# One decoder layer of gated delta rule and mixtures of experts: every engine gets its own order of the round

## The chip, the cores and the metric

The kernel runs on one core of one Trainium2 chip. The metric is the device time in microseconds from one launch, the median of several runs. The core's engines are TensorE (PE; its weight loads are PEld), VectorE (DVE), ScalarE (ACT), GpSimd (POOL) and SyncE (SP), which here only issues transfers. Each engine works through its own list of instructions in order and waits on semaphores that other engines raise.

## The reference

An input x of 4 sequences with 256 tokens of 256 features goes through three layers, each followed by a layer norm. The second and third are mixtures of experts, which the change doesn't touch. The first is a gated delta rule with 16 key heads and 32 value heads of 128 features:

```python
qkv = x @ Wqkv;  z = x @ Wz;  a = x @ Wa;  b = x @ Wb
q, k, v = split(silu(causal_conv(qkv, conv_w, taps=4)))    # not across sequences
q, k = l2norm(q) / sqrt(128), l2norm(k)                    # each for two value heads
g, beta = -exp(A_log) * softplus(a + dt_bias), sigmoid(b)
def step(S, q_t, k_t, v_t, g_t, b_t):                      # from S = 0 in each sequence
    S = S * exp(g_t)
    delta = (v_t - k_t @ S) * b_t
    S = S + outer(k_t, delta)
    return S, q_t @ S
y = o * silu(z)
y = y * rsqrt(mean(y * y) + 1e-6) * norm_w
x = layernorm(x + y @ Wout)
```

## The kernel before

The recurrence is computed in chunks of 128 tokens: a sequence has two chunks, and the two value heads of a key head are done together. A round of the head loop is one key head i of 16, with four "sets", one for each sequence b. For a set, a triangular matrix is inverted by doubling blocks over seven levels, and the result gives the outputs.

Each set goes through a chain of 23 steps (STEPS, L36): T0; for the levels 1 to 6 the pair AT and TZ; then W0, AW, CO for the first chunk, X, the same three for the second, then O, YT and SS. A step is a few matmuls into the set's PSUM bank PS[b], and an instruction of another engine that takes the bank out again: VectorE for T0 (L770), AT (L778), AW (L783), CO (L788), X (L794) and O (L801); ScalarE for TZ (L597, L601), W0 (L605) and YT (L611). The next step's matmuls wait for that. GpSimd has the other half of T0 (L480), the square of y (L485) and its inverse root (L494).

Beside the chains there are 36 "jobs" in a round, each in a few stages on different engines (STAGES, L45). C (8 of them: k, q and two v, by half of the tokens) is the projection (L846), the convolution's first tap on ScalarE (L527), three taps on VectorE (L761) and a silu (L543). N (4) is the norm of k and q: a square on GpSimd (L435), a sum by TensorE (L870), logarithm and exponential on ScalarE (L551, L554), a product on GpSimd (L439). K0 and K1 (4 each) are the decayed products of keys and queries: masks (L462), exponentials (L588, L589), products (L883), decays (L741), for K1 a unit diagonal (L473) and a float16 copy (L573). V (4) transposes v (L890) and copies it twice (L568, L576). Z (4) is the gate's projection (L876) with its silu (L561). O (8) is the output projection (L897), added to acc by VectorE (L730). The jobs share a ring of four PSUM banks PJ in the order in which TensorE comes to them.

The order of the work is written out by hand in slots. A round has 28 (ALL), set b starts its chain at slot STARTS[b], a step per slot, and every job has a slot for its first stage (SLOTS), its others following by the lags in STAGES. Some jobs are done a round ahead (C, N and set 0's K0, K1, V) and six O jobs a round behind. `walk` (L272) gives every engine the same slots; within a slot an engine takes the chain steps of the four sets first and then the stages due there:

```python
for slot in range(ALL + (TAIL + 5 if part == "last" else 1)):
    for b, start in enumerate(STARTS):
        at = slot - start
        if 0 <= at < len(STEPS) and (slot < ALL or part == "last"):
            each_set(STEPS[at], b, i, part)
...
    for to, n, name, engine in table:
        if to == slot and engine == me:
            stage(jobs[n], name, *bank(turn[n], i), i + ahead[n])
```

A start-up (`walk_first`) does the jobs of the first head; round 0 and the last, 15, are written out on their own and rounds 1 to 14 are a loop. SyncE loads the weights of the next round (`head`, L390): wA and cw behind the silu of all four C, wO behind the last O projection, Gb behind the masks, wZ behind the last Z. ScalarE's exponential and logarithm are in one table of functions and silu in another; `ln_exp` (L513) asks for the first where it isn't loaded (the loads of L516), and those at L543 and L561 are put in ahead of a silu.

Of the kernel before, what the change touches and what calls it, by code (L numbers as in the profile page):

```python
# [8 lines left out]
P = 128  # L9
B, S, D = 4, 256, 256  # L10
# [65 lines left out]


def arrange(jobs, slots, end):


    table = sorted((min(slot + lag, end), n, k, name, engine) for n, (job, slot) in enumerate(zip(jobs, slots))
                   for k, (name, engine, lag) in enumerate(STAGES[job[0]]))
    turn = [n for _, n, _, _, engine in table if engine == "pe"]
    return [(slot, n, name, engine) for slot, n, _, name, engine in table], {n: k for k, n in enumerate(turn)}
# [35 lines left out]
def build(nc, x, ids, ctx_in, cu, Wqkv, Wz, Wa, Wb, conv_w, A_log, dt_bias, norm_w, Wout,  # L120
# [5 lines left out]
    with stack:  # L126
# [98 lines left out]
        wA_in, wZ_in, wO_in, cw_in, Gb_in = sem("wA_in"), sem("wZ_in"), sem("wO_in"), sem("cw_in"), sem("Gb_in")  # L225
# [6 lines left out]
        gm_done, e_done, r_done = two("gm_done"), two("e_done"), two("r_done")  # L232
        diag_done, ah_done = two("diag_done"), two("ah_done")
# [10 lines left out]
        RING = len(BODY) // NJB  # L244
# [5 lines left out]
        TAIL = max(STARTS) + len(STEPS) - ALL  # L250
# [4 lines left out]
        TABLES = {}  # L255
        for part in ("first", "loop", "last"):
            kept = [(j, ahead, slot) for (j, ahead), slot in zip(BODY, SLOTS, strict=True)
                    if not (ahead < 0 and part == "first" or ahead > 0 and part == "last")]
            if part == "last":
                kept += [(j, 0, slot + ALL) for (j, ahead), slot in zip(BODY, SLOTS) if ahead < 0]  # L260
            jobs_ = [j for j, _, _ in kept]
            table_, turn_ = arrange(jobs_, [slot for _, _, slot in kept], ALL + (TAIL + 4 if part == "last" else 0))
            base = len(FIRST_TURN) - (0 if part == "first" else BEHIND)
            TABLES[part] = (jobs_, [ahead for _, ahead, _ in kept], table_, {n: k + base for n, k in turn_.items()})

        def place(job, part, whose=0):


            jobs, ahead, _, turn = TABLES[part]
            return turn[next(n for n, j in enumerate(jobs) if j == job and ahead[n] == whose)]  # L270

        def walk(i, part, me, each_set, stage):  # L272

            jobs, ahead, table, turn = TABLES[part]
            for slot in range(ALL + (TAIL + 5 if part == "last" else 1)):
                for b, start in enumerate(STARTS):
                    at = slot - start
                    if 0 <= at < len(STEPS) and (slot < ALL or part == "last"):
                        each_set(STEPS[at], b, i, part)
                    elif 0 <= at + ALL < len(STEPS) and part != "first" and slot < ALL:  # L280
                        each_set(STEPS[at + ALL], b, i - 1, "loop")
                for to, n, name, engine in table:
                    if to == slot and engine == me:
                        stage(jobs[n], name, *bank(turn[n], i), i + ahead[n])
# [51 lines left out]
        with nc.Block() as block:  # L336
            @block.sync
            def _(sp):
# [6 lines left out]
                def load_A(i):  # L345
                    v = lambda a: a.rearrange("(k p) n -> p k n", p=P)
                    q_cols = Wqkv[:, ds(i * P, P)]
                    k_cols = Wqkv[:, ds(i * P + HK * P, P)]
                    v_cols = Wqkv[:, ds(i * 2 * P + 2 * HK * P, 2 * P)]
                    sp.dma_start(wA[:, :, 0, :], v(k_cols)).then_inc(wA_in, 16)  # L350
                    sp.dma_start(wA[:, :, 1, :], v(q_cols)).then_inc(wA_in, 16)
                    sp.dma_start(wA[:, :, 2:4, :].rearrange("p k a n -> p k (a n)"), v(v_cols)).then_inc(wA_in, 16)
                    sp.dma_start(cw[:, 0, :], conv_w[ds(i * P + HK * P, P), :]).then_inc(cw_in, 16)
# [1060 lines left out]
```

## Time and profile before

| | |
|---|---|
| median of 3 runs (lowest to highest) | 1789.22 us (1787.53 to 1789.93) |
| the profiled execution: its time, its span | 1782.42 us, 1780.6 us |
| instructions | 29769 |
| busy over the whole span: TensorE, VectorE, ScalarE, GpSimd | 1396.9, 1032.5, 1127.1, 577.0 us |
| mean granted clock of TensorE, as a share of 2.4 GHz | 0.92 |

The span goes from the first to the last instruction of the profiled execution. Busy time is the time in which an engine executes an instruction; a wait is not busy. A granted clock of 0.5 is 1.2 GHz, one of 1 is 2.4 GHz, and a figure between is a mean over time at either. A busy TensorE is not one at its peak, as its matmuls overlap and their ends are modelled.

### The profile page before, as it was taken

Reading aid. Unit: us, or ns where it says so; the run is one execution under the profiler, and the core shown is the slowest. Engines: PE = TensorE matmul, PEld = TensorE weight load, DVE = VectorE, ACT = ScalarE, POOL = GpSimd, SP = SyncE. Lnnn points to the kernel's source line nnn. Section 1 sums busy time; section 2 is a strip of 40 time slices with the busy share of each in tenths; the row PEclk is TensorE's granted clock in tenths of the full one; section 3 lists DMA queues with packets and bytes.
Section 4 is the critical chain, followed back from the end, with each engine's and each line's share of the span. In section 5 each row is a group of like instructions: output and inputs, shape, how many; then the busy total and the mean of one; then the engine's idle time right before and its main releaser. Section 6 shows DMA issues by size and latency. Waiting matters only on the chain. (4 is left out here: it accounts for less than half of the span.)

```text
span 1780.6 us, 29769 instructions
## 1 busy us (share of the span) xinstructions
PE 1396.9 (78%) x10092; PEld 1011.0 (57%) x10092; DVE 1032.5 (58%) x2157; ACT 1127.1 (63%) x1879; POOL 577.0 (32%) x686
## 2 busy tenths in 40 slices
PE   4577787778787788777777777887778788598997
PEld 2245555555555555555555555555555557477886
DVE  6456555666656565666656565665566656545334
ACT  2486777777767776777686767777777775223121
POOL 2333333333333333333333333333333333101110
PEclk8789998999989988998999899999999999898999
DMA  2100010101010101010000000001000000200110
GB/s 72 38 24 19 9 40 0 47 0 47 0 39 8 35 12 29 18 29 18 29 18 29 18 29 18 29 18 29 18 27 20 13 22 7 55 6 13 53 35 30
DMA packets 47858, 44.73 MB, mean 25 GB/s; under 512 B 13744, under 2 KB 43440, under 8 KB 47824
## 3 DMA queue, kind: packets, MB, share of 16 engines
q1 hardware_dynamic: 46848, 44.20, 8.4%
q8 instruction: 19, 0.31, 0.1%
q10 hardware_dynamic: 976, 0.10, 0.0%
q14 instruction: 15, 0.12, 0.0%
HBM read 43.11 MB, written 1.18 MB: 25 GB/s over the span
## 5 line engine op out<-in xcount | busy, mean ns | idle before, releaser
L761 DVE SCALAR_TENSOR_TENSOR cv<-PJ,cw,cv 128x510 f32<-128x510 f32 (+2 forms) x384 | 284.1, 741 | 21.3 <-ACT cv L527 15.1
L846 PE MATMUL PJ<-xT,wA 128*128 128x512 f32 x512 | 294.7, 706 | 2.1 <-DVE cv L761 1.2
L778 DVE TENSOR_TENSOR Zn<-PS,lev 128x256 f16<-128x256 f32 x384 | 159.6, 419 | 131.7 <-PE PS L921 130.1
L597 ACT CAST both<-PS 128x512 f16<-128x512 f32 x320 | 186.5, 583 | 77.1 <-PE PS L932 74.5
L921 PE MATMUL PS<-both,Ah 128*128 128x64 f16 x1536 | 114.0, 202 | 140.9 <-ACT both L597 140.0
L473 POOL TENSOR_SCALAR_AFFINE_SELECT AP<-AP 128x256 f32<-128x256 f32 x128 | 49.6, 409 | 531.5 <-DVE AP L741 531.4
L921 PEld LDWEIGHTS PS<-both,Ah 128*128 128x128 f16 x1536 | 84.0, 103 | 197.8 <-ACT both L597 183.0
L741 DVE TENSOR_TENSOR AP<-PJ,Ex 128x512 f32<-128x512 f32 (+1 forms) x256 | 135.3, 550 | 73.6 <-ACT Ex L589 55.5
L730 DVE SCALAR_TENSOR_TENSOR acc<-PJ,rs,acc 128x256 f32<-128x256 f32 x256 | 118.6, 478 | 100.5 <-PE PJ L897 98.5
L516 ACT ACT_TABLE_LOAD x123 | 157.8, 1283 | 2.2
L846 PEld LDWEIGHTS PJ<-xT,wA 128*128 128x128 f32 x512 | 108.5, 229 | 89.2 <-issue 83.6
L527 ACT ACTIVATE cv<-PJ,cw 128x512 f32<-128x512 f32 x128 | 87.9, 687 | 111.4 <-PE PJ L846 106.1
L897 PE MATMUL PJ<-wO,yT 128*128 128x256 f32 x512 | 152.2, 424 | 0.9 <-ACT yT L611 0.9
L439 POOL TENSOR_TENSOR KQ<-KQ,ln 128x512 f32<-128x512 f32 x64 | 81.2, 1269 | 214.7 <-ACT ln L554 214.6
L930 PE MATMUL PS<-Zn,both 128*128 128x64 f16 x1280 | 128.6, 202 | 27.4 <-DVE Zn L778 24.1
L932 PE MATMUL PS<-both,Zn 128*128 128x64 f16 x1536 | 147.1, 201 | 0.1
L883 PE MATMUL PJ<-KQ 128*128 128x512 f32 (+1 forms) x256 | 118.7, 548 | 21.2 <-DVE cv L761 20.3
L930 PEld LDWEIGHTS PS<-Zn,both 128*128 128x128 f16 x1280 | 100.6, 103 | 46.4 <-DVE Zn L778 31.3
L932 PEld LDWEIGHTS PS<-both,Zn 128*128 128x128 f16 x1536 | 112.8, 104 | 24.1 <-issue 21.7
L876 PE MATMUL PJ<-wZ,xT 128*128 128x256 f32 x512 | 124.8, 387 | 0.0
L1125 ACT ACTIVATE sg<-PJ 128x512 f32<-128x512 f32 x48 | 28.7, 598 | 142.8 <-PE PS L1335 113.0
L783 DVE TENSOR_TENSOR rr<-R,PS 128x256 f16<-128x256 f32 x128 | 53.5, 418 | 99.5 <-PE PS L949 98.1
(173 smaller groups left out, 3175.6 us busy)
## 6 DMA issues: line engine op xcount, KB each, us to landing
Gb<-g_rows SPq DMA_DIRECT2D x32, 512.0 KB, 5.0
wA<-in_L_attn_Wqkv SPq DMA_DIRECT2D x32, 128.0 KB, 2.3
wA<-in_L_attn_Wqkv SPq DMA_DIRECT2D x16, 256.0 KB, 2.9
wZ<-in_L_attn_Wz SPq DMA_DIRECT2D x16, 256.0 KB, 2.7
wO<-in_L_attn_Wout SPq DMA_DIRECT2D x16, 256.0 KB, 2.7
wg<-in_L_ffn_Wg SPq DMA_DIRECT2D x8, 256.0 KB, 3.3
wu<-in_L_ffn_Wu SPq DMA_DIRECT2D x8, 256.0 KB, 3.7
wd<-in_L_ffn_Wd SPq DMA_DIRECT2D x8, 256.0 KB, 2.8
```

Source lines behind the costliest of these rows:

```text
L516: nc.scalar.preload_act_table_set(LN_EXP)
L597: nc.scalar.copy(new_columns(both[b], st[1]), PS[b][:, :].rearrange("p (x b w) -> p x b w", x=2, w=1 << st[1])).then_inc(act_step[b], 1)
L741: last = nc.vector.tensor_tensor(to[t][:, h, :, :], PJ[r][:, 0:2 * width].rearrange("p (a t) -> p a t", a=2), Ex[s][:, h:h + 1, of:of + wi ...
L761: nc.vector.scalar_tensor_tensor(cv[hf][:, :, s:S], src, cw[:, t, TAPS - 1 - s:TAPS - s], cv[hf][:, :, s:S], ALU.mult, ALU.add).then_inc(p ...
L778: nc.vector.tensor_tensor(parted(Zn[:, b, n - 1, :, :], n, 0), packed(PS[b][:, 0:4 * H], n), mask.to_broadcast((P, 4, H >> n, 1 << n)), AL ...
L846: last = nc.tensor.matmul(PJ[r][:, :], wA[:, k, t, :], xT[:, k, hf * HALF:(hf + 1) * HALF], start=(k == 0), stop=(k == KT - 1))
L876: last = nc.tensor.matmul(PJ[r][:, n_ * 2 * P:(n_ + 1) * 2 * P], xT[:, k, tok:tok + P], wZ[:, k, :], start=(k == 0), stop=(k == KT - 1))
L883: nc.tensor.matmul(PJ[r][:, 0:2 * width].rearrange("p (a t) -> p a t", a=2), KQ[:, 0, j0:j0 + P], KQ[:, :, j0:j0 + width], start=True, sto ...
L897: last = nc.tensor.matmul(PJ[r][:, h * D:(h + 1) * D], yT[:, h, tok:tok + P], wO[:, h, :], start=True, stop=True)
L921: last = nc.tensor.matmul(packed(low, n)[:, u], Ah[b][:, h, c, :], parted(Tn[b], n, 0)[:, u], start=True, stop=True)
L930: nc.tensor.matmul(packed(low, n)[:, u], Tt[b][:, u, :], parted(Zn[:, b, n - 1, :, :], n, 0)[:, u], start=True, stop=True)
L932: last = nc.tensor.matmul(packed(high, n)[:, u], Zn[:, b, n - 1, u, :], parted(Tt[b], n, 1)[:, u], start=True, stop=True)
```

## The change

The slots go. JOBS and CHAIN hold, for each engine by itself, the place of each stage and each chain step in that engine's order of the round: TensorE has places 0 to 135, ScalarE 0 to 79, VectorE 0 to 107, GpSimd 0 to 27. A number of 140 (ALL) or more is the same place in the round after. The second field of a job says how many rounds ahead it is done (1), or that it is a round behind (-1); all eight O and two of the Z are behind now. The numbers of a job follow its stages in STAGES, for TensorE those named product, sum, transpose or project, for ScalarE tap0, silu, rsqrt, exp, float16, half, full, and so on.

A projection of C or Z is two stages, so that other work can stand between its halves (for C the two halves of the contraction, for Z the two blocks of 128 tokens), and the exponentials of K0 are two, one for each value head. The waits that the slots had made needless are written out (on readers of a tile in the round before). wA has a semaphore for each of its four parts, each part is loaded with its taps cw once its own silu of the round is done, and SyncE's order in a round is wA's parts 0, 2, 3, 1, then wZ and Gb, then wO, which waits for the first add of every output. Rounds 0 and 1 and the last are written out, and the loop is 2 to 14. `part_of` makes each engine's list.

```diff
-ALL = 28
-STARTS = [0, 7, 14, 21]
+ALL = 140
+JOBS = [
+    (("C", 0, 0), 1, [6, 11, 3, 10, 12, 13, 12]),
+    (("C", 0, 1), 1, [73, 77, 41, 61, 62, 64, 49]),
+    (("C", 1, 0), 1, [22, 27, 15, 21, 22, 24, 21]),
+    (("C", 1, 1), 1, [94, 97, 52, 73, 74, 76, 63]),
+    (("C", 2, 0), 1, [43, 47, 22, 34, 35, 36, 30]),
+    (("C", 2, 1), 1, [114, 118, 66, 91, 92, 93, 73]),
+    (("C", 3, 0), 1, [53, 57, 31, 43, 44, 45, 42]),
+    (("C", 3, 1), 1, [130, 132, 75, 103, 104, 105, 79]),
+    (("N", 0, 0), 1, [6, 35, 18, 13]),
+    (("N", 0, 1), 1, [19, 104, 59, 24]),
+    (("N", 1, 0), 1, [10, 61, 37, 20]),
+    (("N", 1, 1), 1, [23, 129, 74, 27]),
+    (("K0", 0, 0), 1, [17, 51, 57, 106, 80, 85]),
+    (("K0", 1, 0), 0, [0, 0, 2, 0, 5, 7]),
+    (("K0", 2, 0), 0, [3, 8, 19, 40, 29, 32]),
+    (("K0", 3, 0), 0, [12, 33, 36, 72, 54, 56]),
+    (("K1", 0, 0), 1, [131, 101, 26, 78]),
+    (("K1", 1, 0), 0, [1, 8, 4, 9]),
+    (("K1", 2, 0), 0, [41, 33, 9, 28]),
+    (("K1", 3, 0), 0, [67, 57, 16, 45]),
+    (("V", 0, 0), 1, [121, 67, 70]),
+    (("V", 1, 0), 0, [48, 26, 29]),
+    (("V", 2, 0), 0, [93, 53, 56]),
+    (("V", 3, 0), 0, [107, 60, 65]),
+    (("Z", 0, 0), 0, [82, 84, 47]),
+    (("Z", 1, 0), 0, [62, 68, 38]),
+    (("Z", 2, 0), -1, [7, 17, 14]),
+    (("Z", 3, 0), -1, [21, 26, 16]),
+    (("O", 0, 0), -1, [32, 19, 23]),
+    (("O", 0, 1), -1, [58, 48, 49]),
+    (("O", 1, 0), -1, [52, 37, 40]),
+    (("O", 1, 1), -1, [88, 69, 72]),
+    (("O", 2, 0), -1, [111, 87, 89]),
+    (("O", 2, 1), -1, [127, 97, 100]),
+    (("O", 3, 0), -1, [99, 75, 77]),
+    (("O", 3, 1), -1, [124, 95, 96]),
+]
+CHAIN = {
+    "pe": [
+        [4, 10, 14, 19, 23, 30, 34, 37, 42, 46, 51, 54, 60, 65, 70, 76, 80, 85, 90, 95, 101, 122],
+        [28, 38, 49, 55, 64, 71, 74, 79, 83, 86, 91, 96, 100, 102, 109, 113, 117, 123, 126, 134, 142, 155],
+        [63, 69, 75, 81, 87, 92, 98, 103, 108, 112, 116, 120, 125, 135, 143, 148, 153, 158, 164, 171, 176, 185],
+        [89, 105, 110, 115, 119, 128, 133, 145, 149, 152, 156, 160, 165, 169, 173, 179, 184, 190, 196, 199, 206, 218],
+    ],
+    "act": [
+        [4, 10, 17, 20, 25, 32, 35, 46, 71],
+        [23, 34, 39, 44, 50, 55, 58, 68, 146],
+        [40, 48, 54, 61, 64, 72, 77, 147, 167],
+        [62, 69, 76, 141, 145, 151, 153, 164, 183],
+    ],
+    "dve": [
+        [0, 3, 9, 17, 25, 31, 38, 53, 55, 59, 67, 70, 82, 94],
+        [16, 28, 42, 51, 58, 63, 71, 81, 84, 88, 99, 102, 106, 155],
+        [47, 52, 60, 68, 78, 83, 90, 107, 142, 146, 154, 158, 166, 186],
+        [66, 79, 86, 98, 141, 144, 151, 160, 167, 170, 179, 181, 190, 205],
+    ],
+    "pool": [
+        [2, 25, 141],
+        [8, 145, 147],
+        [15, 151, 154],
+        [22, 158, 161],
+    ],
+}
+LOADS = [("A", 0, 0), ("A", 2, 1), ("A", 3, 2), ("A", 1, 3), ("G", 0, 5), ("Z", 0, 144), ("O", 0, 146)]
...
 STAGES = {
-    "C": [("project", "pe", 0), ("tap0", "act", 0), ("tap1", "dve", 1), ("tap2", "dve", 1), ("tap3", "dve", 2),
+    "C": [("project0", "pe", 0), ("project1", "pe", 0), ("tap0", "act", 0), ("tap1", "dve", 1), ("tap2", "dve", 1), ("tap3", "dve", 2),
           ("silu", "act", 3)],
     "N": [("square", "pool", 0), ("sum", "pe", 1), ("rsqrt", "act", 1), ("scale", "pool", 2)],
-    "Z": [("project", "pe", 0), ("silu", "act", 0)],
-    "K0": [("mask", "pool", 0), ("exp", "act", 1), ("product", "pe", 2), ("decay0", "dve", 2), ("decay1", "dve", 3)],
+    "Z": [("project0", "pe", 0), ("project1", "pe", 0), ("silu", "act", 0)],
+    "K0": [("mask", "pool", 0), ("exp0", "act", 1), ("exp1", "act", 1), ("product", "pe", 2), ("decay0", "dve", 2), ("decay1", "dve", 3)],
     "K1": [("product", "pe", 0), ("decay", "dve", 1), ("diagonal", "pool", 1), ("float16", "act", 2)],
     "V": [("transpose", "pe", 0), ("half", "act", 0), ("full", "act", 1)],
     "O": [("project", "pe", 1), ("add0", "dve", 1), ("add1", "dve", 2)],
...
+ENDS = {"pe": [st for st in STEPS if st != "SS"],
+        "act": [st for st in STEPS if st[0] in ("TZ", "W0") or st == "YT"],
+        "dve": [st for st in STEPS if st in ("T0", "O", "SS") or st[0] in ("AT", "AW", "CO", "X")],
+        "pool": ["T0", "O", "SS"]}
...
-BODY = ([(j, -1) for j in O_JOBS[2:]] + [(j, 0) for j in PREPARE[1] + PREPARE[2] + PREPARE[3] + Z_JOBS]
-        + [(("C", t, half), 1) for half in range(2) for t in range(4)]
-        + [(("N", t, half), 1) for half in range(2) for t in range(2)]
-        + [(j, 1) for j in PREPARE[0]] + [(j, 0) for j in O_JOBS[:2]])
-BEHIND = sum(ahead < 0 for _, ahead in BODY)
-SLOTS = ([2, 3, 9, 10, 16, 17] + [0, 4, 6] + [6, 11, 13] + [13, 18, 20] + [7, 14, 21, 27]
-         + [3, 6, 9, 12, 17, 20, 23, 26] + [7, 10, 22, 25] + [20, 25, 27] + [22, 23])
...
+        def part_of(part, me):
+            found = [(slot % ALL, (st, b), -(slot // ALL)) for b in range(B)
+                     for st, slot in zip(ENDS[me], CHAIN[me][b], strict=True)]
+            for n, (job, ahead, slots) in enumerate(JOBS):
+                for (name, engine, _), slot in zip(STAGES[job[0]], slots, strict=True):
+                    if engine == me and not (ahead > 0 and part == "last"):
+                        found.append((slot, (n, name), ahead))
+            if part == "first":
+                found = [(slot, what, ahead) for slot, what, ahead in found if ahead >= 0]
+            if part == "last":
+                found += [(slot + ALL, what, 0) for slot, what, ahead in found if ahead < 0]
+            return sorted(found, key=lambda f: f[0])
...
+            for slot, what, ahead in part_of(part, me):
+                if isinstance(what[0], int):
+                    n, name = what
+                    turn = TURN[part][n, slot // ALL]
+                    stage(JOBS[n][0], name, *bank(turn, i), i + ahead)
+                else:
+                    each_set(*what, i + ahead, (part, slot // ALL, i))
...
+        def rounds(engine, me, each_set, stage, fresh=None):
+            walk(0, "first", me, each_set, stage)
+            walk(1, "loop", me, each_set, stage)
+            with engine.Fori(2, HK - 1) as i:
+                if fresh:
+                    fresh()
+                walk(i, "loop", me, each_set, stage)
+            walk(HK - 1, "last", me, each_set, stage)
...
+                def load_A(i, t):
+                    at = {0: ds(i * P + HK * P, P), 1: ds(i * P, P)}.get(t) or ds(i * 2 * P + (2 * HK + t - 2) * P, P)
+                    sp.dma_start(wA[:, :, t, :], Wqkv[:, at].rearrange("(k p) n -> p k n", p=P)).then_inc(wA_in[t], 16)
+                    sp.dma_start(cw[:, t, :], conv_w[at, :]).then_inc(wA_in[t], 16)
...
+                def load(kind, t, i, part, body):
+                    if kind == "A":
+                        for r in range(2):
+                            sp.wait_ge(mix_done[r], i * 4 + t + 1)
+                        apart(sp)
+                        load_A(i + 1, t)
+                    elif kind == "G":
+                        for s in range(2):
+                            sp.wait_ge(gm_done[s], (i + 1) * 2)
+                        apart(sp)
+                        load_G(i + 1)
+                    elif kind == "Z":
+                        r, m = bank(max(turn for (n, late), turn in TURN[part].items() if JOBS[n][0][0] == "Z"
+                                        and JOBS[n][1] == Z_LAST and not late), body)
+                        sp.wait_ge(pj_full[r], m + 1)
+                        apart(sp)
+                        load_Z(i + 1)
+                    else:
+                        for b in range(B):
+                            sp.wait_ge(acc_chain[b], (i + 1) * 2)
+                        apart(sp)
+                        load_O(i + 1)
+                def loads(i, part):
+                    for kind, t, slot in sorted(LOADS, key=lambda a: a[2] % ALL):
+                        if slot < ALL and part != "last" or slot >= ALL and part != "first":
+                            load(kind, t, i - slot // ALL, part, i)
...
-                                pool.wait_ge(norm_done[hf], i * 2 + t)
+                                pool.wait_ge(rn_done[hf], i * 2 + t)
...
+                        for b in range(2 * hf, 2 * hf + 2):
+                            if not first(i):
+                                act.wait_ge(diag_done[b] if t < 2 else r_done[b], i * 2 if t < 2 else i)
...
-                        decays(t, i)
+                        decays(t, i, [int(name[3])])
...
+                        pe.wait_ge(wA_in[t], i * 32 + 32)
+                        k = int(name[-1])
+                        last = nc.tensor.matmul(PJ[r][:, :], wA[:, k, t, :], xT[:, k, hf * HALF:(hf + 1) * HALF],
+                                                start=(k == 0), stop=(k == KT - 1))
+                        if k == KT - 1:
+                            last.then_inc(pj_full[r], 1)
```

## Rows read from the trace of the kernel before

**Rows 1.** Stretches: from:to, length, busy us of five engines, clock, DMA, GB/s.

```profile
72.00:163.00 91.00, 67.81 (x452) 42.23 (x453) 43.59 (x85) 63.80 (x106) 31.15 (x37) 0.81 0.05 15
347.00:1271.00 924.00, 729.23 (x5680) 513.57 (x5677) 561.29 (x1160) 674.09 (x1119) 338.00 (x410) 0.92 0.08 23
1457.00:1545.00 88.00, 66.32 (x642) 55.00 (x640) 51.67 (x120) 39.53 (x79) 27.31 (x36) 0.96 0.02 4
1545.00:1780.60 235.60, 212.16 (x944) 178.10 (x944) 107.49 (x266) 55.70 (x93) 25.27 (x20) 0.94 0.12 36
```

**Rows 2.** SyncE's issues in order of time: start us, us, what.

```profile
163.01 0.40 SPq L350 DMA_DIRECT2D wA<-in_L_attn_Wqkv  x1
...
864.94 0.38 SPq L366 DMA_DIRECT2D wO<-in_L_attn_Wout  x1
...
1363.33 0.38 SPq L350 DMA_DIRECT2D wA<-in_L_attn_Wqkv  x1
```

**Rows 3.** Waits of TensorE, 347 to 1271 us: us in total, times, longest.

```profile
PE PS L921 <- ACT both L597: 88.2, 46, 3.1
PE PS L912 <- ACT Ah L574: 25.8, 20, 2.6
...
PE PS L949 <- ACT W L605: 14.5, 20, 1.4
PE PJ L870 <- DVE cv L761: 13.7, 10, 1.4
PE PJ L883 <- DVE cv L761: 13.2, 10, 1.5
```

**Rows 4.** Groups of ScalarE, 347 to 1271 us: count, busy us, mean ns, idle before.

```profile
L516 ACT ACT_TABLE_LOAD x80 | 102.6, 1283 | 1.4
L543 ACT ACT_TABLE_LOAD x50 | 64.2, 1283 | 0.9
L527 ACT ACTIVATE cv<-PJ,cw 128x512 f32<-128x512 f32 x80 | 55.0, 687 | 70.0 <-PE PJ L846 66.8
...
L561 ACT ACT_TABLE_LOAD x30 | 38.5, 1283 | 0.5
```

**Rows 5.** All engines in order of time, 829 us on: start, us, [idle before].

```profile
827.89 1.28 ACT L516 ACT_TABLE_LOAD   x1
...
829.18 0.51 ACT L588 ACTIVATE Ex<-gm,bcur 128x256 f32<-128x256 f32 x1
...
830.69 1.28 ACT L561 ACT_TABLE_LOAD   x1
...
831.98 0.60 ACT L561 ACTIVATE sz<-PJ 128x512 f32<-128x512 f32 x1
832.48 0.58 ACT L597 CAST both<-PS 128x512 f16<-128x512 f32 x1
...
833.11 0.29 PE L921 MATMUL PS<-both,Ah 128*128 128x64 f16 x4 [3.12 <-ACT both L597]
...
833.44 0.42 DVE L778 TENSOR_TENSOR Zn<-PS,lev 128x256 f16<-128x256 f32 x1 [1.40 <-PE PS L921]
```

**Rows 6.** TensorE in order of time, at 786 and at 834 us.

```profile
786.54 0.29 PE L921 MATMUL PS<-both,Ah 128*128 128x64 f16 x4 [1.56 <-ACT both L597]
...
786.91 1.96 PE L846 MATMUL PJ<-xT,wA 128*128 128x512 f32 x4
...
834.00 3.58 PE L846 MATMUL PJ<-xT,wA 128*128 128x512 f32 x4
```

**Rows 7.** VectorE in order of time: the taps of the projection at 786.91.

```profile
791.45 1.52 DVE L761 SCALAR_TENSOR_TENSOR cv<-PJ,cw,cv 128x510 f32<-128x510 f32 x2
...
794.83 0.73 DVE L761 SCALAR_TENSOR_TENSOR cv<-PJ,cw,cv 128x506 f32<-128x506 f32 x1
```

**Rows 8.** Transfers: issues, KB each, median us from issue to landing.

```profile
wA<-in_L_attn_Wqkv SPq DMA_DIRECT2D x32, 128.0 KB, 2.3
```

More of the change, by code:

```diff
@@ L82, in arrange @@
                    for k, (name, engine, lag) in enumerate(STAGES[job[0]]))
-    turn = [n for _, n, _, _, engine in table if engine == "pe"]
+    turn = [n for _, n, _, name, engine in table if engine == "pe" and name == first_pe(jobs[n])]
     return [(slot, n, name, engine) for slot, n, _, name, engine in table], {n: k for k, n in enumerate(turn)}
@@ L243, in build @@
         LN_EXP = "natural_log_exp_and_others"
-        RING = len(BODY) // NJB
+        RING = len(JOBS) // NJB
         def bank(number, i):
             return number % NJB, number // NJB + i * RING
-        TAIL = max(STARTS) + len(STEPS) - ALL
         FIRST_TABLE, FIRST_TURN = arrange(FIRST, FIRST_SLOTS, 100)
-        TABLES = {}
-        for part in ("first", "loop", "last"):
[L257 to L262, printed above, removed]
+        def part_of(part, me):
[10 more added lines that the diff above has]
+            return sorted(found, key=lambda f: f[0])
@@ L263, in build @@
+        TURN = {}
+        for part in ("first", "loop", "last"):
             base = len(FIRST_TURN) - (0 if part == "first" else BEHIND)
[L264 to L270, printed above, removed]
+            own_jobs = [(what[0], slot // ALL) for slot, what, _ in part_of(part, "pe")
+                        if isinstance(what[0], int) and what[1] == first_pe(JOBS[what[0]][0])]
+            TURN[part] = {n: k + base for k, n in enumerate(own_jobs)}
@@ L272, in walk @@
         def walk(i, part, me, each_set, stage):
[L274 to L284, printed above, removed]
+            for slot, what, ahead in part_of(part, me):
[5 more added lines that the diff above has]
+                    each_set(*what, i + ahead, (part, slot // ALL, i))
@@ new lines, in z_silu @@
+        def z_silu(b, at):
+            part, late, body = at
+            n = next(n for n, (job, _, _) in enumerate(JOBS) if job == ("Z", b, 0))
+            r, m = bank(TURN[part][n, late], body)
+            return pj_free[r], m + 1
+        def rounds(engine, me, each_set, stage, fresh=None):
[6 more added lines that the diff above has]
+            walk(HK - 1, "last", me, each_set, stage)
@@ L406, in _ @@
-                head(0, "first")
-                with sp.Fori(1, HK - 1) as i:
-                    head(i, "loop")
-                next_O(HK - 1, "last")
+                def load(kind, t, i, part, body):
[20 more added lines that the diff above has]
+                        load_O(i + 1)
@@ L497, in _ @@
                 walk_first("pool", stage)
-                walk(0, "first", "pool", step, stage)
-                with pool.Fori(1, HK - 1) as i:
-                    walk(i, "loop", "pool", step, stage)
-                walk(HK - 1, "last", "pool", step, stage)
+                rounds(pool, "pool", step, stage)
             @block.scalar
@@ L588, in decays @@
+                    for h in heads:
                         nc.scalar.activation(Ex[s][:, h, 0:S], gm[s][:, h, 0:S], ACT.Exp, bias=bcur[:, 2 * b, h:h + 1])
@@ L615, in _ @@
                 walk_first("act", stage)
-                walk(0, "first", "act", step, stage)
-                with act.Fori(1, HK - 1) as i:
-                    table[0] = None
-                    walk(i, "loop", "act", step, stage)
-                walk(HK - 1, "last", "act", step, stage)
+                rounds(act, "act", step, stage, lambda: table.__setitem__(0, None))
             @block.vector
@@ L812, in heads @@
                     walk_first("dve", mine)
-                    walk(0, "first", "dve", step, mine)
-                    with dve.Fori(1, HK - 1) as i:
-                        walk(i, "loop", "dve", step, mine)
-                    walk(HK - 1, "last", "dve", step, mine)
+                    rounds(dve, "dve", step, mine)
                 unbroken = dve.value_load(flag[0:1, 0:1], min_val=0, max_val=1)
@@ L978, in _ @@
                 walk_first("pe", stage)
-                walk(0, "first", "pe", step, stage)
-                with pe.Fori(1, HK - 1) as i:
-                    walk(i, "loop", "pe", step, stage)
-                walk(HK - 1, "last", "pe", step, stage)
+                rounds(pe, "pe", step, stage)
         attention.close()
```

134 lines of the change are left out of this document (62 added, 72 removed).

## The prediction, made before the changed kernel was run

> **What bounds the kernel now.** I read busy time and granted clock by stage first [rows 1], then the issues of SyncE, which recur once in a round and so give its length [rows 2], then what TensorE waited for [rows 3], the groups of ScalarE [rows 4], and last one stretch in order of time in which such a wait is seen whole [rows 5, 6].
>
> The profiled execution took 1782.4 us, its span 1780.6, where [rows 1] end. The load of wA recurs from 163.01 to 1363.33 us in 13 steps [rows 2], so a round of the head loop takes 92.3 us. The start-up takes 72 us, round 0 91 us, rounds 1 to 14 92.3 us each, the last round with its tail 88 us and the expert layers 235.6 us [rows 1]. The change touches the rounds alone.
>
> In the ten rounds from 347 to 1271 us TensorE is busy for 72.9 us of a round, ScalarE 67.4, VectorE 56.1, GpSimd 33.8, at a granted clock of 0.92 [rows 1]. No engine is full: TensorE, the busiest, stands idle for 19.5 us (92.4 less 72.9). Of that, 12.9 us are waits for ScalarE's copies: 88.2, 25.8 and 14.5 us in ten rounds [rows 3]. The other 6.6 us are waits for VectorE, 2.7 of them for a PSUM bank that the convolution's last tap gives back (13.7 and 13.2) [rows 3].
>
> Why ScalarE is late shows in [rows 5]. At 827.89 it loads a table, runs exponentials, loads again at 830.69, runs a gate's silu, and only at 832.48 makes the copy that a chain of set steps needs. TensorE had been idle for 3.12 us. Then the clock has halved: the four matmuls of a projection at 834.00 take 3.58 us where they took 1.96 at 786.91 [rows 6]. So a long hold-up in ScalarE's queue is paid twice. The slots cause it: in a slot every engine takes the chain steps first and then all stages due there, and a whole exponential stage with its table switches is one lump, wherever the chains stand.
>
> **The change, part by part.**
> *Table loads.* A round has now (80+50+30)/10 = 16 loads of 1.283 us [rows 4]. In ScalarE's new order the functions come as exp (slots 0, 2, 8), silu (12, 14, 16), exp (18, 19), silu (21, 30), exp (33, 36, 37), silu (38 to 49), exp (51, 57, 59), silu (63, 73), exp (74), silu (79): 10 switches. Six loads less are 7.7 us of ScalarE's work: 67.4 falls to 59.7. In [rows 5] the exponential starts 0.01 us after its load, so a switch costs 1.29 us. The Trainium skill (ScalarE: Activation LUTs, section What ACT_TABLE_LOAD costs) gives about 2.66 us for a switch, a drain included; by it six switches would be 16 us and ScalarE's load 51.4, and the third rival below 1543. No such drain stands in [rows 5], so the row decides.
>
> *Own order.* Nothing is computed more or less: 136 TensorE stages, 80 of ScalarE, 108 of VectorE and 28 of GpSimd in a round, at today's durations. What can change is waiting. Is there time enough for the chains? One level costs 0.29 us for AT, 0.42 for the mask, 0.58 for the copy [rows 5]; AT and TZ together are started within 0.37 us [rows 6], so TZ with its end takes at most 0.66. With four hand-overs near 0.05 (833.06 to 833.11) a level is at most 2.2 us. In TensorE's new order the AT steps of set 0 stand at 10, 19, 30, 37, 46 and 54, seven at the least apart. At 72 us a slot is on average 0.53 us, so a level gets 3.7 us or more. The chains don't bind; stalls of in-order queues can.
>
> *Split projections.* Each half is the same matmuls, so the split costs nothing by itself; it lets chain steps in between. What it can cost: a bank is taken at the first half and freed by tap 3. Now that is 786.91 to 795.56, 8.65 us [rows 6, 7]. A bank is wanted again four jobs later; tightest is C(3,1) at TensorE's slot 130, whose bank is wanted at slot 6 of the next round: 12 slots, 6.4 us. Bare work is 1.96 + 0.69 + 1.52 + 0.73 = 4.9 us [rows 4, 6, 7]. So from nothing to 2.2 us a round; I take nothing beyond the 2.7 us of bank waits that stay in the sum.
>
> *Split exponentials.* The same passes: nothing by itself. The longest lump stays about as long: slots 78, 79 and 0 hold two loads, a silu and two passes of an exponential, 2.57 + 0.50 + 0.75 = 3.8 us [rows 5]. But the copy behind it, set 3's TZ4 at slot 1, belongs to matmuls at TensorE's slot 9, 4.8 us into the round, and TZ3 is copied ahead of the lump (slot 76). The lump lies where no copy is due. If that cover failed, such a lump would cost TensorE 3.1 us as at 833.11.
>
> *Loads by SyncE.* Eight issues for wA and cw in place of six, 0.38 us each [rows 2], on a queue that waits most of the round: nothing. But wA's first part now stands behind wO, which waits for every output add (below).
>
> *Extra waits.* Those of ScalarE on old readers are for steps most of a round earlier: nothing. GpSimd's orders hold 33.8 us of work, half of the new round: nothing.
>
> *Sum.* I take the waits for ScalarE away and keep the other 6.6 us. Between none and all of the 12.9, none is nearest, since ScalarE gets lighter and copies now stand ahead of its lumps. With no stall near 3 us the clock should stay up: at 0.92, (1 - 0.92)/0.5 = 16% of 92.3, 14.8 us, ran at half clock; at full clock that work takes 7.4 less. TensorE then needs 72.9 - 7.4 = 65.5 us, and the round 65.5 + 6.6 = 72.1 us, above ScalarE's 59.7 and VectorE's 56.1. Saved: 14 x (92.3 - 72.1) + (91.0 - 72.1) = 301.7 us; the last round with its tail I leave at 88, as its chains run with little else to hide behind before and after. 1782.4 - 301.7 = 1480.7 us. The profiled run is 0.4% under the median of 1789.22; in terms of the median, 1486 us.
>
> **Rivals.**
> *No stall at all* (TensorE full): 65.5 us a round, 1782.4 - 400.7 = 1382. For: every level has 1.7 times its need. Against: the 6.6 us of waits for VectorE have no cause that the change removes.
> *The clock stays at 0.92*: TensorE keeps its 72.9 us, the round is 79.5, the time 1782.4 - 190.7 = 1592. For: many gaps near 1 us stay, as TensorE hands work to two engines at every step. The Trainium skill (TensorE: Matmul & The Clock Gate, section A second HAM failure mode: psum-queue depth-cycling) says that short idles while cycling through PSUM banks can keep the clock swinging without one long stall. Against: the slow projection follows a gap of 3.12 us, the fast one comes right behind a gap of 1.56 us [rows 5, 6].
> *Only the table loads are won*, new in-order waits taking the place of the old: 92.3 - 7.7 = 84.6 us a round, 1782.4 - 114.2 = 1668. For: each engine's order is fixed, so one late stage holds all behind it. Against: the room in the chains above.
> *Slower, by SyncE's queue*: wA's first part, for TensorE's slot 6 of 136, stands behind wO's wait for the add at VectorE's slot 97 of 108. From 0.898 of one round to 1.044 is 0.146 round: 10.5 us at 72.1, 13.5 at 92.3. It must hold two issues (0.76 [rows 2]), the landing (2.3 [rows 8]) and VectorE's lag behind its even place. Above a lag of 7.4 us the round grows past 72.1; above 10.4 it is over 92.3 and the kernel slower, TensorE standing at slot 6 with set 3's TZ4 and set 0's first level queued behind. Each further us of lag is 1/0.146 = 6.8 us a round: 11.4 us would give about 1782.4 + 15 x 6.8 = 1884. Against: VectorE has 16 us idle in a round of 72 in which to catch up. For: wO now goes out at 864.94, before wA and not blocked by it [rows 2], so no row prices this wait.
> That the change doesn't do what it says can't be: the table fixes the order of the instructions.
>
> **How the numbers follow.** Forecast (68 to 78 us a round, about 1420 to 1570 us) 0.60; no stall 0.12; the clock stays 0.10; only the loads 0.09; no difference 0.03; slower 0.06. About 0.2%, 3.6 us, can be told from no change. Faster 0.91, same 0.03, slower 0.06. The range goes from 1390 (66 us a round) to 1650 (83 us): it leaves out about a third of the first rival, most of the third, and the last two, 0.2 in all.
>
> **What would show it.** wA's loads recur near 72 us; 10 table loads a round; TensorE's waits for copies down from 12.9 to under 3 us a round; a granted clock of 0.97 or more; waits for VectorE near 6.6 us. Wrong if a load of wA ends TensorE's wait, if the clock stays at 0.92, or if copies still hold TensorE for 5 us or more.

## The result, and the profile after

The changed kernel takes 1343.89 us, the median of 4 runs (1341.22 to 1346.54), beside 1788.38 us (1785.83 to 1789.93, 4 runs) for the kernel before: a ratio of 0.7516, with a 95% interval from 0.7493 to 0.7538. The profiled execution took 1341.34 us, its span 1339.5. That is faster, as forecast, but 142 us below the forecast of 1486 and below the range, which began at 1390.

Four stretches of the changed kernel answer to [rows 1] (from:to, length, busy us of TensorE, its weight loads, VectorE, ScalarE and GpSimd, clock, DMA share, GB/s): round 0 with the first steps of round 1, ten rounds, the last round with its tail, the expert layers.

```profile
62.00:128.00 66.00, 54.10 (x403) 32.15 (x404) 39.72 (x77) 53.04 (x99) 32.07 (x38) 0.92 0.05 19
320.00:960.00 640.00, 640.00 (x5684) 481.10 (x5683) 557.81 (x1163) 590.12 (x1062) 336.59 (x410) 1.00 0.11 33
1030.00:1103.00 73.00, 64.10 (x652) 54.64 (x652) 52.23 (x121) 37.92 (x79) 27.10 (x36) 1.00 0.03 9
1103.00:1339.50 236.50, 211.90 (x944) 177.71 (x944) 107.53 (x266) 55.75 (x93) 25.29 (x20) 0.94 0.12 36
```

In the ten rounds TensorE is busy for 640.00 of 640 us at a clock of 1.00, where before it was busy for 729.23 of 924 at 0.92 [rows 1]. The view of its waits, which gave [rows 3], has no line at all for this stretch.

SyncE's issues answer to [rows 2] (start us, us, what):

```profile
447.55 0.38 SPq L439 DMA_DIRECT2D wO<-in_L_attn_Wout  x1
448.66 0.38 SPq L428 DMA_DIRECT2D wA<-in_L_attn_Wqkv  x1
...
511.49 0.38 SPq L439 DMA_DIRECT2D wO<-in_L_attn_Wout  x1
512.60 0.38 SPq L428 DMA_DIRECT2D wA<-in_L_attn_Wqkv  x1
```

The issues recur every 63.94 us: a round went from 92.3 to 63.94 us. wA's first part follows wO by 1.1 us.

Now the waiting has passed to the other engines. The two longest waits of ScalarE in the ten rounds (us in total, times, longest):

```profile
ACT both L685 <- PE PS L1018: 18.0, 40, 0.7
ACT cv L600 <- PE PJ L930: 10.7, 39, 0.4
```

Before, TensorE waited for the copy `both` [rows 3]; after, the copy waits for TensorE. ScalarE's table loads answer to [rows 4] (count, busy us, mean ns, idle before):

```profile
L589 ACT ACT_TABLE_LOAD x50 | 64.2, 1283 | 0.9
...
L619 ACT ACT_TABLE_LOAD x40 | 51.3, 1283 | 0.8
...
L639 ACT ACT_TABLE_LOAD x10 | 12.8, 1283 | 0.2
```

That is 10 loads a round in place of 16. A lump like the one that held TensorE up in [rows 5] is still there. Here is ScalarE in order of time in the changed kernel, and behind it TensorE at the end of the same stretch:

```profile
513.86 0.58 ACT L685 CAST both<-PS 128x512 f16<-128x512 f32 x1
...
515.34 1.28 ACT L619 ACT_TABLE_LOAD   x1
516.64 0.63 ACT L619 ACTIVATE VV<-cv 128x512 f32<-128x512 f32 x1
517.28 1.28 ACT L589 ACT_TABLE_LOAD   x1
518.58 0.51 ACT L675 ACTIVATE Ex<-gm,bcur 128x256 f32<-128x256 f32 x1
...
519.35 0.59 ACT L685 CAST both<-PS 128x512 f16<-128x512 f32 x1
```

```profile
517.00 1.10 PE L930 MATMUL PJ<-xT,wA 128*128 128x512 f32 x2
...
517.94 1.03 PE L961 MATMUL PJ<-wZ,xT 128*128 128x256 f32 x4
...
519.15 0.28 PE L1007 MATMUL PS<-both,Ah 128*128 128x64 f16 x4
519.27 1.10 PE L930 MATMUL PJ<-xT,wA 128*128 128x512 f32 x2
520.21 0.28 PE L1007 MATMUL PS<-both,Ah 128*128 128x64 f16 x4
```

From one copy to the next pass 5.5 us, two loads among them, and TensorE doesn't stop. By CHAIN, both copies are set 3's. Until the second is done (519.94), TensorE's order has half a projection, half a gate projection, a step of set 0 (519.15), which waits for VectorE and not for ScalarE, and the other half of the projection. The step of set 3 that needs the copy stands behind these, at 520.21. Before, a stretch of this kind cost TensorE 3.12 us and then the clock.

**Where the 441 us went.** The first step T0 of set 0 on GpSimd marks the rounds: it starts at 78.33, 162.37 and 1456.60 us before (rounds 0, 1 and 15) and at 79.22, 134.75 and 1030.29 after. So the start-up grew by 0.9 us, round 0 fell from 84.0 to 55.5, rounds 1 to 14 from 92.45 to 63.97 each (398.7 in all), the last round with its tail from 88.7 to 72.9, and the expert layers grew by about 1.0: 28.5 + 398.7 + 15.8 - 1.9 = 441.1 = 1780.6 - 1339.5. Part of what round 0 lost is only moved: two O and two Z jobs more than before are left to the round after it. That is about 5 us of TensorE, an estimate from the 0.87 us that half a gate projection takes until the next step starts (517.94 to 518.81), with as much for an O.

### The profile page after: what moved, and what is told of

The parts are those of the page before. It is cut to its first block and busy times, and to the rows that moved or that the text cites. A ratio compares the mean times of both kernels' runs of the same rounds, so it can differ in the third digit from the quotient of the medians.

```text
span 1339.5 us, 30321 instructions
## 1 busy us (share of the span) xinstructions
PE 1260.2 (94%) x10092; PEld 957.9 (72%) x10092; DVE 1026.6 (77%) x2157; ACT 997.3 (74%) x1789; POOL 575.1 (43%) x686
## 5 line engine op out<-in xcount | busy, mean ns | idle before, releaser
L930 PE MATMUL PJ<-xT,wA 128*128 128x512 f32 x512 | 273.2, 619 | 2.2 <-DVE cv L850 1.4
L513 POOL TENSOR_TENSOR sq<-KQ 128x512 f32<-128x512 f32 x64 | 66.6, 1041 | 171.0 <-ACT KQ L619 171.0
L961 PE MATMUL PJ<-wZ,xT 128*128 128x256 f32 x512 | 138.3, 392 | 0.0
L983 PE MATMUL PJ<-wO,yT 128*128 128x256 f32 x512 | 137.7, 392 | 0.0
L1018 PE MATMUL PS<-both,Zn 128*128 128x64 f16 x1536 | 133.4, 193 | 0.4 <-DVE Zn L867 0.4
L1016 PE MATMUL PS<-Zn,both 128*128 128x64 f16 x1280 | 115.8, 193 | 4.2 <-DVE Zn L867 2.4
L961 PEld LDWEIGHTS PJ<-wZ,xT 128*128 128x128 f32 x512 | 90.8, 190 | 21.3 <-issue 13.9
L930 PEld LDWEIGHTS PJ<-xT,wA 128*128 128x128 f32 x512 | 86.2, 193 | 27.5 <-issue 21.0
L1007 PE MATMUL PS<-both,Ah 128*128 128x64 f16 x1536 | 99.9, 193 | 4.4 <-ACT both L685 3.7
L969 PE MATMUL PJ<-KQ 128*128 128x512 f32 (+1 forms) x256 | 103.1, 505 | 0.9 <-POOL KQ L517 0.9
L589 ACT ACT_TABLE_LOAD x78 | 100.1, 1283 | 1.4
```

The lines of the kernel that those rows point to most:

```text
L930: last = nc.tensor.matmul(PJ[r][:, :], wA[:, k, t, :], xT[:, k, hf * HALF:(hf + 1) * HALF], start=(k == 0), stop=(k == KT - 1))
L961: last = nc.tensor.matmul(PJ[r][:, n_ * 2 * P:(n_ + 1) * 2 * P], xT[:, k, tok:tok + P], wZ[:, k, :], start=(k == 0), stop=(k == KT - 1))
L983: last = nc.tensor.matmul(PJ[r][:, h * D:(h + 1) * D], yT[:, h, tok:tok + P], wO[:, h, :], start=True, stop=True)
L1007: last = nc.tensor.matmul(packed(low, n)[:, u], Ah[b][:, h, c, :], parted(Tn[b], n, 0)[:, u], start=True, stop=True)
L1016: nc.tensor.matmul(packed(low, n)[:, u], Tt[b][:, u, :], parted(Zn[:, b, n - 1, :, :], n, 0)[:, u], start=True, stop=True)
L1018: last = nc.tensor.matmul(packed(high, n)[:, u], Zn[:, b, n - 1, u, :], parted(Tt[b], n, 1)[:, u], start=True, stop=True)
```

## The experiments

The theory: the gain is the order itself. While a copy is on its way, TensorE always has something else to do that is ready. The rivals: it is the finer waits and loads (a semaphore for each part of wA), the six table loads less, or the two splits. All were timed in three rounds against the kernel before; the ratios are to that, with a 95% interval, and the changed kernel stands at 0.7516.

**old_order.** The changed code, its splits, waits and semaphores included, with the order of the old slots in its tables:

```diff
-    (("O", 1, 0), -1, [52, 37, 40]),
+    (("O", 1, 0), -1, [14, 10, 14]),
...
-        [4, 10, 17, 20, 25, 32, 35, 46, 71],
+        [4, 8, 10, 21, 26, 30, 33, 45, 56],
...
-LOADS = [("A", 0, 0), ("A", 2, 1), ("A", 3, 2), ("A", 1, 3), ("G", 0, 5), ("Z", 0, 144), ("O", 0, 146)]
+LOADS = [("A", 0, 0), ("A", 1, 1), ("A", 2, 2), ("A", 3, 3), ("O", 0, 144), ("G", 0, 5), ("Z", 0, 6)]
```

> The changed kernel's code with the old order: the place numbers are worked out from the old slots, so that every engine has the order of instructions that it had before, halves side by side. Kept of the change are the finer loads and semaphores of wA and the waits written out, and SyncE's loads stand as before, but in the new code. Theory A (order): the old time, 1770 to 1800, with 16 table loads a round and 19 us of TensorE idle. Theory B, that the finer waits and loads carry a part: 1750 or less.

Measured: 1795.81 us, 1.0044 [1.0027, 1.0061]. Ten rounds of it, and TensorE's longest waits there:

```profile
347.00:1271.00 924.00, 724.13 (x5612) 507.42 (x5609) 556.17 (x1149) 664.31 (x1103) 332.44 (x405) 0.92 0.07 22
```

```profile
PE PS L1010 <- ACT both L688: 95.5, 50, 3.3
PE PS L1001 <- ACT Ah L660: 20.6, 19, 2.6
PE PS L1019 <- DVE Zn L870: 16.4, 14, 1.6
```

With the old order everything of before is back: the round, the clock of 0.92, the waits, those for VectorE too (67.8 us in these ten rounds). So the finer waits and loads of the new code win nothing by themselves; in the old order they cost 0.4%. The gain comes with the new order. The fewer table loads and the places of the split halves are parts of that order, and this run undoes them with the rest; the next ones take them singly.

**slots_no_loads.** The kernel before, its slots kept, with both silus as plain copies and all table loads of the rounds left out:

```diff
-                        nc.scalar.activation(dst, cv[hf][:, :, :].rearrange("p b t -> p (b t)"), ACT.Silu).then_inc(
+                        nc.scalar.activation(dst, cv[hf][:, :, :].rearrange("p b t -> p (b t)"), ACT.Copy).then_inc(
...
-                    table[0] = None
```

> The kernel before, slots untouched, with both silus replaced by plain copies, so that a round has no table load at all and ScalarE some 20 us less to do (67 to 47). The silus are left out of the result. Theory A, that a slot's lockstep holds TensorE up whatever ScalarE's load: 80 us a round or more, 1600 and up, and the waits for VectorE, 6.6 us a round, stay. Theory B, that TensorE waited for late ScalarE alone, VectorE's waits being the same lateness handed on: TensorE's 12.9 us go, the waits for VectorE too, and the round comes under 72 us, below 1480.

Measured: 1569.57 us, 0.8796 [0.8757, 0.8836], about 78.8 us a round. Ten rounds, and TensorE's longest waits there:

```profile
347.00:1147.00 800.00, 686.59 (x5762) 494.27 (x5761) 562.07 (x1176) 468.76 (x972) 340.61 (x415) 0.98 0.10 28
```

```profile
PE PJ L880 <- DVE cv L758: 23.2, 10, 2.3
PE PJ L867 <- DVE cv L758: 18.9, 10, 1.9
PE PS L961 <- DVE W L785: 17.2, 11, 1.6
PE PS L918 <- ACT both L595: 16.9, 22, 1.1
```

The time lies between the two theories. Without its loads ScalarE is seldom late (two of the waits are for it, 26.3 us in all), and the round falls by 13.6 us, nearly half of what the new order wins. But even with all 16 loads gone, 20 us of ScalarE's round, the slots keep the round 15 us longer than the new order has it with 10 loads. TensorE stands idle for 11.2 us a round ((800 - 686.6) in 10.2 rounds), and 8.4 of these (84.9 us in all) now end with VectorE, whose work is unchanged. These waits belong to the slots, not to ScalarE: here theory A holds.

**proj_whole, exp_whole, both_whole.** The two halves of every projection side by side in TensorE's order, at the place of the first; the two exponentials of each K0 side by side in ScalarE's; both:

```diff
-    (("C", 0, 0), 1, [6, 11, 3, 10, 12, 13, 12]),
+    (("C", 0, 0), 1, [6, 7, 3, 10, 12, 13, 12]),
```

```diff
-    (("K0", 2, 0), 0, [3, 8, 19, 40, 29, 32]),
+    (("K0", 2, 0), 0, [3, 8, 9, 40, 29, 32]),
```

> The changed kernel with the second half of every q/k/v and gate projection set right behind the first in TensorE's order; nothing else moves. TensorE's rounds are full (63.94 us of 63.94). If the order is what counts and the split only fills (theory A), a whole projection delays the chain steps behind it by at most 0.9 us, which the chains' room takes: 1344 to 1365. If the split is what took the 6.6 us of waits for VectorE away (theory B), part of them comes back: 3 us a round or more, 1390 and up.

> The changed kernel with the second head's exponential right behind the first in ScalarE's order, as one lump; nothing else moves, table loads come to 8 a round in place of 9, as set 2's second exponential leaves the pair it stood with or not. Theory A: ScalarE has some 5 us of a round free, so 1344 to 1360. Theory B: a lump of 1.5 us or more in front of copies brings waits of TensorE for copies back, 2 us a round or more, 1375 and up.

> Both splits undone at once: projections and exponentials are whole stages, each at the place of its first half, in the changed kernel's orders otherwise. Theory A: 1344 to 1385, so nine tenths of the gain stay. Theory B: half of the gain or more goes, 1560 and up.

Measured: 1402.94 us, 0.7853 [0.784, 0.7866], a round of 67.96; 1352.51 us, 0.7571 [0.7559, 0.7584], 64.45; 1405.73 us, 0.787 [0.7857, 0.7883], 68.05. So the splits are worth 59 and 9 us in these orders, 62 together, and 383 of the 444 us stay without them. proj_whole came out in theory B's range, exp_whole in A's, both_whole above A's and far below B's. An order made for whole projections was not tried. Ten rounds of proj_whole, and TensorE's waits there:

```profile
343.00:1022.00 679.00, 651.44 (x5680) 484.86 (x5679) 554.92 (x1160) 587.77 (x1061) 335.85 (x410) 1.00 0.10 31
```

```profile
PE PS L1007 <- ACT both L685: 11.2, 20, 0.6
PE PS L1035 <- ACT W L695: 7.7, 10, 0.8
PE PS L1028 <- DVE R L884: 4.1, 10, 0.4
```

Most of the waits end with ScalarE's copies, not with VectorE as theory B had it, and only 1.7 us in ten rounds are for a bank. A whole projection holds back the chain step behind it, and its copy then comes late for the step after: that is my reading of these names. The round grew by 4.0 us, of which 2.8 are waits ((679 - 651.44) in ten rounds). The other 1.3 are busy time: TensorE shows 65.2 us a round for the same matmuls that show 63.94 where it never waits. (exp_whole has 10 loads a round, as the changed kernel has; the counts in its expectation were wrong.)

**proj_late.** The same, with the whole projection at the place of the second half:

```diff
-    (("C", 0, 0), 1, [6, 11, 3, 10, 12, 13, 12]),
+    (("C", 0, 0), 1, [9, 10, 3, 10, 12, 13, 12]),
```

> As proj_whole, but every projection stands whole at the place of its second half: the matmuls end where they end in the changed kernel, and the chain steps between the halves go up to 0.9 us earlier instead of later. If proj_whole lost its 59 us because a whole projection delays the chain steps behind it (theory A), they come back: 1344 to 1360. If a block of 1.8 us on TensorE is itself the loss, wherever it stands (theory B), about the 1403 of proj_whole: 1390 and up.

Measured: 1390.85 us, 0.7795 [0.7781, 0.781], a round of 66.90, with VectorE ending the longest wait in 600 us:

```profile
PE PS L1016 <- DVE Zn L867: 12.2, 27, 0.7
```

Three quarters of what proj_whole cost a round stay at the other place too (3.0 of 4.0 us), as theory B has it. So most of it goes with the block's length, as far as two places can show.

**more_loads.** A table load ahead of every exponential or logarithm stage, 17 a round:

```diff
-                    if table[0] != LN_EXP:
-                        nc.scalar.preload_act_table_set(LN_EXP)
+                    nc.scalar.preload_act_table_set(LN_EXP)
```

> The changed kernel, order untouched, with a table load ahead of every exponential and logarithm stage: 17 loads a round in place of 10, 9.0 us more for ScalarE, which is busy 59.0 us of 63.94. Theory A, that the order is the gain and the saved loads only keep ScalarE under TensorE: ScalarE becomes the bound at 68 to 70 us a round, 1400 to 1440. Theory B, that the saved loads themselves carry a large part (6 of them are 7.7 us a round in my sum): 9 us and its waits come back in full with the clock falling, 1480 and up.

Measured: 1422.76 us, 0.796 [0.794, 0.7979], a round of 68.5. A stretch of 600 us of its rounds:

```profile
320.00:920.00 600.00, 572.97 (x4993) 418.08 (x4992) 491.30 (x1016) 589.31 (x990) 294.13 (x359) 1.00 0.10 30
```

Seven loads are 9.0 us of work; the round grew by 4.6, and ScalarE is full (589 of 600). It has about 4 us a round to spare, and what goes beyond that sets the round, as theory A has it. And with one load a round more than the old kernel, 366 of the 444 us stay: the saved loads are not the bulk of the gain.

**late_copies, early_copies.** 22 of ScalarE's 36 chain copies of a round change places with the stage behind them, or ahead of them. Nothing is added:

```diff
-        [4, 10, 17, 20, 25, 32, 35, 46, 71],
+        [4, 10, 18, 21, 26, 33, 36, 47, 71],
```

```diff
-        [4, 10, 17, 20, 25, 32, 35, 46, 71],
+        [3, 9, 16, 19, 25, 31, 35, 45, 70],
```

> The changed kernel with 22 of ScalarE's 36 chain copies exchanged with the job stage behind them, so that these copies come one stage (0.5 to 2.0 us) later, as they did at the end of a slot's lump; table loads stay 10 a round. Theory A, a chain has 1.7 times the time that it needs, so the exact place doesn't count: 1344 to 1365. Theory B, the gain hangs on the place of single copies: 3 us a round or more, 1390 and up.

> The opposite of late_copies: 22 of the 36 chain copies exchanged with the job stage ahead of them, one stage earlier; ScalarE, which has 4 us of a round free, then waits for TensorE's matmuls at the head of its queue. Theory A: 1344 to 1370, as its free time covers it. Theory B: 1390 and up, and ScalarE's waits for TensorE more than double from 3.9 us a round.

Measured: 1419.18 us, 0.795 [0.7937, 0.7964], a round of 68.65; and 1460.15 us, 0.8183 [0.817, 0.8197], 72.0. In 600 us of late_copies TensorE waits for the copy:

```profile
PE PS L1007 <- ACT both L685: 21.7, 53, 0.8
```

In 600 us of early_copies the copy waits for TensorE instead, and the stages behind it in ScalarE's queue wait with it, until TensorE lacks what they make, under other names:

```profile
ACT both L685 <- PE PS L1018: 86.6, 75, 2.6
```

```profile
PE PJ L955 <- POOL sq L513: 15.0, 8, 1.9
PE PS L1028 <- DVE R L884: 10.9, 8, 1.4
```

Both came out as theory B. With 22 copies one place too late a round costs 4.7 us more, with 22 one too early 8. The table is tight on both sides.

**less_tensor, sum_f32r, f32r_less.** The opposite question: with TensorE full, does work taken off it shorten the round? In less_tensor and f32r_less half of the gate's contraction is left out; in sum_f32r and f32r_less the norms' sums of squares are made in the type float32r, in one matmul in place of float32's two:

```diff
-                        for k in range(KT):
+                        for k in range(1):
```

```diff
-        sq = [own(f"sq{r}", [P, HALF]) for r in range(2)]
+        sq = [own(f"sq{r}", [P, HALF], mybir.dt.float32r) for r in range(2)]
...
-                        nc.tensor.matmul(PJ[r][:, :], ones, sq[hf][:, :], start=True, stop=True).then_inc(pj_full[r], 1)
+                        nc.tensor.matmul(PJ[r][:, :], ones_r[:, :], sq[hf][:, :], start=True, stop=True).then_inc(pj_full[r], 1)
```

> The changed kernel with the gate projected from half of its features: 16 of 32 matmuls of a round left out (half of the contraction is missing from the gate), about 3.5 us of TensorE, all else and the order the same. Theory A, TensorE's own work is the pace of the round: the round falls by 2.5 to 3.5 us until ScalarE's 59 us show, 1290 to 1308. Theory B, the orders hold each other and a TensorE that is always busy is only how the trace models its ends: less than 1 us a round, 1330 and up.

> The changed kernel with the norms' sums of squares (4 stages of a round, each two passes of 512 columns in float32) as one pass in the reduced float32 form that the expert layers already use. TensorE saves 4 x 0.64 = 2.5 us a round, by the experts' 0.22 us for a pass of 512 columns against 0.86 for the sum. Theory A: 1344 - 15 x 2.5 = 1306, between 1300 and 1320. Theory B: 1335 and up.

> The sums of squares as one pass, as in sum_f32r, and in addition the gate projection over half of its contraction, as in less_tensor (the output is then not the reference's). By the rows of the changed kernel the second edit takes 3.4 us of TensorE's work out of a round (32 matmuls of 128x256 a round at 0.39 us become 16), but alone it shortened the round by 1.33 us, from 63.94 to 62.61, while the single-pass sums alone shortened it by 2.2 us, to 61.73. Theory A, the round is TensorE's own work, and the half contraction is only worth less than its rows say because part of the time in those rows is overlap: both savings add, 61.73 - 1.33 = 60.4 us a round or less, about 1290 us, TensorE without a wait. Rival B, right under TensorE's work there is another limit, the four orders holding one another, and the two edits take the round down to it, not further: 61.2 to 62.0 us a round, 1300 to 1313 us, and waits of TensorE come up in the trace.

Measured: 1322.5 us, 0.7398 [0.738, 0.7416], a round of 62.61; 1311.11 us, 0.7335 [0.7317, 0.7352], 61.73; 1300.78 us, 0.7279 [0.7267, 0.7291], 61.12. The stretch from 320 to 920 us of the three, in this order:

```profile
320.00:920.00 600.00, 596.02 (x5291) 428.70 (x5291) 534.85 (x1113) 561.50 (x1016) 322.47 (x395) 1.00 0.11 34
```

```profile
320.00:920.00 600.00, 600.00 (x5497) 459.14 (x5496) 539.94 (x1129) 566.30 (x1033) 326.21 (x399) 1.00 0.11 34
```

```profile
320.00:920.00 600.00, 590.95 (x5386) 432.72 (x5386) 547.35 (x1141) 571.63 (x1043) 328.27 (x400) 1.00 0.11 34
```

sum_f32r is the fastest version that leaves nothing out, inside its theory A: its round is 2.2 us shorter than the changed kernel's with TensorE still never waiting. The gate's cut takes 3.4 us of matmuls out of a round (its rows fall from 82.0 us in 9.4 rounds to 51.3 in 9.6) and gives 1.33, between its two theories. Of the other 2.1 us only 0.4 show as idle time ((600 - 596.02) in 9.6 rounds). The other 1.7 stand as busy time with less work in it, which suggests that rows of busy time hide short waits. Together the two edits give 2.82, less than the 3.5 by which they would add, and short waits come up in f32r_less:

```profile
PE PJ L975 <- DVE cv L856: 2.3, 10, 0.2
PE PS L1041 <- ACT W L701: 2.3, 10, 0.2
PE PS L1013 <- ACT both L691: 2.0, 9, 0.2
```

A round of 61.12 lies between theory A (60.4 or less) and rival B (61.2 to 62.0); the time, 1300.78, is in B's range, and B's waits are there. So TensorE's work sets the pace of the changed kernel, but less than some 3 us a round above another limit. That this limit is the four orders holding one another is the likely reading and not shown: ScalarE, the next fullest, is busy for 58.2 us of that round (571.63 in 9.8 rounds), so it isn't full.

## Why the prediction was wrong

**Right.** The direction, and the mechanism up to the sum. Ten table loads a round; ScalarE's work 59.0 us a round (590.12 in 10.01 rounds; forecast 59.7); the 12.9 us of waits for its copies gone, all of them; the clock at 1.00, by which TensorE's work shrinks; no wait behind SyncE's queue. A switch costs 1.30 us (515.34 to 516.64). The Trainium skill (ScalarE: Activation LUTs, section What ACT_TABLE_LOAD costs) gives about 1283 ns for the load, which the trace has to the nanosecond, and a drain that makes it 2.66; no drain stands in these rows, so the choice of the row was right. The rival at 0.92 did not come. The Trainium skill's rule on short idles (TensorE: Matmul & The Clock Gate, section A second HAM failure mode: psum-queue depth-cycling) stood beside it, and the changed kernel can't test it, as its rounds have no idles; slots_no_loads, with 11.2 us a round in waits of up to 2.3 us, has 0.98.

**The step that failed: "take the waits for ScalarE away and keep the other 6.6 us".** These waits for VectorE went too, the 2.7 us for a bank among them: in ten rounds TensorE has no wait at all. That is 14 x 6.6 = 92 of the 139.4 us between the forecast for the profiled run, 1480.7, and its 1341.3. The rival that had them go was given 0.12 because they had "no cause that the change removes". The runs show that the order was the cause. In the slots, with ScalarE lighter by 20 us, waits for VectorE rise from 6.6 to 8.4 us a round (slots_no_loads); in the new code with the old order they are back (old_order); the new order has none with the same work of VectorE. It isn't the split: whole projections bring back only 0.6 us a round that ends with VectorE (5.8 us in ten rounds of proj_whole). What a wait names is the engine that came last, and the order decides which that is. The bounds "none or all" should have been put to all 19.5 us of idle time, not to the 12.9 alone.

**Three terms mis-sized.** TensorE's own round is 63.97 us, not 65.5: 14 x 1.53 = 21 us. For an order with waits 65.5 was right: at a clock of 1.00 TensorE shows 65.0 to 65.4 us of busy time a round in proj_whole, proj_late and late_copies, where 2 to 3 us a round are waits. So the other 1.5 went with the waits. That a busy row runs on over the start of a wait would explain it; no run shows that this is all. Round 0 fell by 28.5 us, not 18.9: 9.6 more, about half of it, by the estimate above, by the jobs that it leaves to the next. The tail, left at 88 "as its chains run with little else to hide behind", fell by 15.8: its set chains are ordered by the same table, and TensorE's waits in it fell from about 17 to 6 us. With 2.1 us more for a round of 92.45 rather than 92.3 and 1.9 less for the start-up and the experts, 92 + 21 + 9.6 + 15.8 + 2.1 - 1.9 is the 139.

**Sizes that the sum did not need, but which were wrong.** "The split costs nothing by itself": true of its cost, but the sum had no gain from it either, and proj_whole prices it at 59 us. "Every level has 1.7 times its need" suggested that exact places matter little: 22 copies one place late or early on ScalarE cost 75 or 116 us. Slack worked out from mean slot lengths says nothing on what stands directly ahead in an in-order queue.

## What to carry to other kernels

When every engine has a fixed order, first put the whole idle time of the fullest engine into question, whichever engine its waits name, and forecast from that engine's own work at full clock. Give each engine its own balanced order, cut the fullest engine's long stages so that waiting chain steps fit in between, and check that its waits have moved to the others. Here work taken off the full engine then shortened the round, and that ran out after about 3 us.

## What the runs showed that was not expected

- A sum of squares over 128x512 takes one float32r matmul of 477 ns where the float32 form took two, 634 ns each with overlap; for the four of a round the kernel gained 2.2 us. The row of sum_f32r, 600 us of its rounds (count, busy us, mean ns, idle before):

```profile
L961 PE MATMUL PJ<-sq,ones_r 128*128 128x512 f32 x39 | 18.6, 477 | 0.0
```

- TensorE shows 640.00 of 640 us busy in the changed kernel, and 596 of 600 in less_tensor with 3.4 us a round less to do. So busy matmul time does not tell how much room is left. The Trainium skill (Perfetto Trace Analysis, section Identifying the Most-Contended Engine) says that it is not a good measure of how close one is to roofline, and takes, among others, the busy share of the weight loads instead. In the changed kernel that is 481 of 640 us, 75%. What sets the 61.12 us of f32r_less stays open, since the trace spreads 6.6 us of waits over three short ones.
